# Start of a recurrent decoder kernel: loads on two queues, banks zeroed by products, bias behind the input products

### What is the reference?

```python
def step(carry, inp):                       # 128 steps, batch 16
    h_ssm, h_rnn = carry                    # both zero ahead of step 0
    bxt, dxt, gxt, iht = inp                # x @ Bw.T + Bb, ..., x @ W_ih.T + b_ih
    h_ssm = silu(h_ssm @ A.T + bxt)
    hh = h_rnn @ W_hh.T + b_hh
    r = sigmoid(i_r + h_r); z = sigmoid(i_z + h_z)
    n = tanh(i_n + r * h_n)
    h_rnn = (1 - z) * n + z * h_rnn
    fused = gxt[:, :1] * (h_ssm @ Cw.T + Cb + dxt) + gxt[:, 1:2] * (h_rnn @ proj_w.T + proj_b)
...
x = layernorm(x + recurrent(x))
x = layernorm(x + retention(x, ctx))        # keys and values: ctx @ Wk.T, ctx @ Wv.T
x = layernorm(x + mixture_of_experts(x))    # 8 experts, top 2
```

### What was edited?

The loads of `wih`, `whh` and `bst` are issued by ScalarE, the others stay with SyncE, in another order and with semaphores of their own. The banks RZ and NS are zeroed by products of ones with zeros; six such products to another bank run ahead of them. The input products of tile 0 start the work and the bias is added behind them. In step 0, where the state is zero, the products of the state are replaced by two small products on zeros (the one with `at_w`, which carries a bias, stays), and TensorE waits for `wsplit` behind step 0. ScalarE runs one sigmoid on a column ahead of the first step. On VectorE the bias split comes ahead of the work on `whh`.

```diff
# SyncE
             load_in(0, 0, True)
-            sp.dma_start(whh[:], W_hhT).then_inc(q["w_hh"], 16)
-            sp.dma_start(bz[:], b_rows).then_inc(q["w_hh"], 16)
-            sp.dma_start(wih[:], W_ihT.rearrange("(h p) r -> p h r", p=P)).then_inc(q["w_rec"], 16)
-            sp.dma_start(bst[:], bsel).then_inc(q["w_rec"], 16)
-            sp.dma_start(at_w[:], AbE).then_inc(q["w_rec"], 16)
-            sp.dma_start(bw[:], BwT.rearrange("(h p) r -> p h r", p=P)).then_inc(q["w_rec"], 16)
+            sp.dma_start(bz[:], b_rows).then_inc(q["w_rec"], 16)
+            sp.dma_start(bw[:], BwT.rearrange("(h p) r -> p h r", p=P)).then_inc(q["w_in"], 16)
+            sp.dma_start(at_w[:], AbE).then_inc(q["w_sel"], 16)
             load_in(1, 1, True)
# ScalarE
+            act.dma_start(wih[:], W_ihT.rearrange("(h p) r -> p h r", p=P)).then_inc(q["w_in"], 16)
+            act.dma_start(whh[:], W_hhT).then_inc(q["w_hh"], 16)
+            act.dma_start(bst[:], bsel).then_inc(q["w_sel"], 16)
             act.wait_ge(q["init_v"], INIT_V)
             act.wait_ge(q["init_p"], INIT_P)
-            act.wait_ge(q["w_rec"], 16 * 4)
+            nc.scalar.activation(warm[:], epst[:, 0:1], ACT.Sigmoid)
             iteration(0, False, False)
# TensorE
             def in_a(n, j):
...
-                mm(RZ[j][:, 0:NW], bzq[:, 0:RNN], bst[:, 0:NW], True, False)
-                mm(NS[j][:, 0:NW], bzq[:, 0:RNN], bst[:, NW:2 * NW], True, False)
+                in_bias(j)
                 in_half(j, 0)
+
+            def in_bias(j, start=True):
+                mm(RZ[j][:, 0:NW], bzq[:, 0:RNN], bst[:, 0:NW], start, False)
+                return mm(NS[j][:, 0:NW], bzq[:, 0:RNN], bst[:, NW:2 * NW], start, False)
...
-            def rec(g, j, s):
+            def rec(g, j, s, first=False):
...
+                if first:
+                    pe.wait_ge(q["h2_done"], 1)
+                    pe.wait_ge(q["hs_done"], 1)
+                    mm(RZ[j][0:SSM, NW:NW + B], at_w[:], hsb[pj][:, ps * B:(ps + 1) * B], False, False)
+                    mm(RZ[j][:, 3 * P:3 * P + 16], ones16[:], no[:, 0:16], False, False).then_inc(q["rz_ready"], 1)
+                    mm(NS[j][:, NW:NW + 16], ones16[:], no[:, 0:16], False, False).then_inc(q["ns_ready"], 1)
+                    return
...
-                    rec(g, s // ST, s % ST)
+                    rec(g, s // ST, s % ST, not A and s == 0)
+                    if not A and s == 0:
+                        pe.wait_ge(q["wsplit"], 2)
...
-            pe.wait_ge(q["w_rec"], 16 * 4)
+            no = zero[:].bitcast(F16)[0:3 * 32, :]
+            pe.wait_ge(q["pz_ready"], 2)
+            for i in range(PE_WARM):                 # PE_WARM = 6
+                mm(SC[:], ones16[:], no)
+            for bk in RZ + NS:
+                mm(bk[:], ones16[:], no)
+            pe.wait_ge(q["xin0"], 16)
+            pe.wait_ge(q["w_in"], 32)
+            in_half(0, 0)
+            in_b(0)
+            pe.wait_ge(q["bsplit"], 4)
+            pe.wait_ge(q["w_sel"], 32)
             pe.wait_ge(q["init_v"], INIT_V)
             pe.wait_ge(q["init_p"], INIT_P)
-            pe.wait_ge(q["bsplit"], 4)
-            for j in range(2):
-                mm(RZ[j][:, 3 * P:4 * P], bzq[:, 0:RNN], bst[:, 0:P])
-                mm(NS[j][:, NW:2 * NW], bzq[:, 0:RNN], bst[:, 0:NW])
-            in_a(0, 0)
-            in_b(0)
-            pe.wait_ge(q["wsplit"], 2)
+            in_bias(0, False)
             iteration(0, False, False, True)
# VectorE
+            nc.vector.memset(ones16[:], 1.0).then_inc(q["pz_ready"], 1)
+            nc.vector.memset(zero[:], 0.0).then_inc(q["pz_ready"], 1)
             nc.vector.memset(rzb[:], 0.0).then_inc(q["init_v"], 1)
...
-            dve.wait_ge(q["w_hh"], 32)
+            dve.wait_ge(q["w_rec"], 16)
...
+            dve.wait_ge(q["w_hh"], 16)
             nc.vector.tensor_reduce(hmax[:], whh[:], AX.X, ALU.max, apply_absolute_value=True).then_inc(q["hscale"], 1)
...
```

More of the change, by code:

```diff
@@ L48 @@
 RET_DOWN = 2.0 ** -8
+PE_WARM = 6
 CC = {}
@@ L128, in mk_decoder_kernel @@
         sgb = sb("sgb", [SSM, B])
+        warm = sb("warm", [P, 1])
         arena = [sb(f"arena{i}", [P, 4096]) for i in range(3)]
@@ L260, in mk_decoder_kernel @@
         NW = 2 * ST * B
-        names = ("w_hh w_k w_v w_rec w_fin w_att w_late c_load ctx_load0 ctx_load1 ctx_load2 ctx_load3 xin0 xin1 xfin0 xfin1 xres0 xres1 "
+        names = ("w_hh w_k w_v w_rec w_fin w_att w_late w_in w_sel pz_ready c_load ctx_load0 ctx_load1 ctx_load2 ctx_load3 xin0 xin1 xfin0 xfin1 xres0 xres1 "
                  "init_v init_p hscale wsplit pw_ready bsplit k_mm k_mul k_rot v_mm v_copy wsqs csqs nsum cguard nrm_done inv_done scl_done gcent "
@@ L1321, in _ @@
                 nc.vector.memset(hsb[j][SSM:SSM + 2, :], 1.0).then_inc(q["init_v"], 1)
-            nc.vector.memset(zero[:], 0.0).then_inc(q["init_v"], 1)
             for j in range(2):
                 nc.vector.memset(wsum2[j][:], 0.0).then_inc(q["init_v"], 1)
-            nc.vector.memset(ones16[:], 1.0).then_inc(q["init_v"], 1)
-            dve.wait_ge(q["w_hh"], 32)
+            dve.wait_ge(q["w_rec"], 16)
+            nc.vector.tensor_copy(bzp[:], bz[:]).then_inc(q["bsplit"], 1)
+            dve.wait_ge(q["bsplit"], 1)
+            nc.vector.tensor_tensor(bzr, bz[:], bzp[:], ALU.subtract).then_inc(q["bsplit"], 1)
+            nc.vector.tensor_copy(bzq[0:32, :], bzp[0:32, :])
+            dve.wait_ge(q["bsplit"], 2)
+            nc.vector.tensor_copy(bzq[64:96, :], bzr[64:96, :]).then_inc(q["bsplit"], 1)
+            nc.vector.tensor_copy(bzq[32:64, :], bzr[32:64, :])
+            dve.wait_ge(q["bsplit"], 3)
+            nc.vector.tensor_tensor(bzq[64:96, :], bzr[64:96, :], bzq[64:96, :], ALU.subtract).then_inc(q["bsplit"], 1)
+            dve.wait_ge(q["w_hh"], 16)
             nc.vector.tensor_reduce(hmax[:], whh[:], AX.X, ALU.max, apply_absolute_value=True).then_inc(q["hscale"], 1)
-            nc.vector.tensor_copy(bzp[:], bz[:]).then_inc(q["bsplit"], 1)
             dve.wait_ge(q["hscale"], 1)
             nc.vector.tensor_scalar(hup[:], hmax[:], 1.0 / W_TOP, 1.0, ALU.mult, ALU.max).then_inc(q["hscale"], 1)
-            dve.wait_ge(q["bsplit"], 1)
-            nc.vector.tensor_tensor(bzr, bz[:], bzp[:], ALU.subtract).then_inc(q["bsplit"], 1)
             dve.wait_ge(q["hscale"], 2)
@@ L1339, in _ @@
             nc.vector.tensor_scalar(whp[0][:], whh[:], hdown[:, 0:1], None, ALU.mult).then_inc(q["wsplit"], 1)
[L1340 to L1345, removed]
             dve.wait_ge(q["wsplit"], 1)
@@ L1579, in _ @@
                 last.then_inc(q["var3"], 1)
-INIT_V, INIT_P = 10, 3
+INIT_V, INIT_P = 8, 3
 RT_EXP = (2, 9)
```

### What does the profiler show before the change?

The page is one execution under the profiler, slowest core; times in us unless marked ns, Lnnn a source line. Parts: engine busy times, 40 slices in busy tenths (PEclk is TensorE's granted clock), DMA queues, the critical chain, the costliest instruction groups (busy, mean ns, idle before and its releaser), DMA issues.

```text
span 509.2 us, 13431 instructions
## 1 busy us (share of the span) xinstructions
PE 405.5 (80%) x4676; PEld 312.4 (61%) x4676; DVE 382.2 (75%) x1575; ACT 235.2 (46%) x802; POOL 138.6 (27%) x207
## 2 busy tenths in 40 slices
PE   3979889899998999999999676217999999998000
PEld 3535667687786878778777565214677777776000
DVE  4477878987869879797867837686798888894184
ACT  0455265433233333333323224323988888963053
POOL 0013323211212112131201311044135554313384
PEclk9989989999799999999959789556999999999655
DMA  7970119020110201111011000006435656101482
GB/s 249 307 254 1 33 32 321 13 63 3 32 51 1 81 0 37 45 31 51 0 35 41 23 1 21 24 11 210 151 122 167 211 201 204 43 13 48 130 290 103
DMA packets 38238, 46.49 MB, mean 91 GB/s; under 512 B 4283, under 2 KB 32702, under 8 KB 38202
## 3 DMA queue, kind: packets, MB, share of 16 engines
q1 hardware_dynamic: 35002, 36.62, 22.2%
q0 software_dynamic: 3200, 9.40, 5.8%
HBM read 35.04 MB, written 11.01 MB: 90 GB/s over the span
## 4 chain that ended last, share of the span: by engine, by line
PE 45%; DVE 28%; issue 10%; ACT 9%; DMA 4%; POOL 3%; SPq 0%; ACTq 0%; DVEq 0%; POOLq 0%
PE bank L756 43%; DVE h L1123 3%; DVE mb L1114 3%; DVE ub L1112 3%; ACT arena L674 2%; DVE h L1126 2%; DVE hist L1124 2%; DMA wbuf<-in_w 2%; ACT arena L665 1%; DVE st L1186 1%; DVE vp L1460 1%; DVE tm L1155 1%; DVE mb L1115 1%; PE bank L1037 1%; ACT rzb L550 1%
## 5 line engine op out<-in xcount | busy, mean ns | idle before, releaser
L550 ACT ACTIVATE rzb<-bank 128x32 f32<-128x32 f32 x128 | 25.4, 198 | 99.3 <-PE bank L756 98.2
L756 PE MATMUL bank<-h,whp 128*128 128x32 f16 x1152 | 62.8, 185 | 5.1 <-DVE h L1123 2.6
L1112 DVE TENSOR_TENSOR_SCAN ub<-rzb,bank 128x32 f32<-128x32 f32 x128 | 27.9, 218 | 50.1 <-ACT rzb L550 49.1
L756 PE MATMUL bank<-arena 128*128 128x320 f16 x384 | 56.0, 304 | 1.4 <-DVE arena L1507 1.4
L756 PE MATMUL bank<-arena,kp 128*128 128x320 f16 x384 | 54.5, 299 | 0.0
L756 PEld LDWEIGHTS bank<-h,whp 128*128 128x128 f16 x1152 | 42.3, 97 | 15.4 <-DVE h L1126 3.5
L553 ACT ACTIVATE nb<-ub 128x16 f32<-128x16 f32 x128 | 27.9, 218 | 47.2 <-DVE ub L1112 47.2
L756 PEld LDWEIGHTS bank<-arena 128*128 128x128 f16 x384 | 37.7, 100 | 16.4 <-DVE arena L1507 1.6
L756 PEld LDWEIGHTS bank<-hsb,at_w 66*64 66x64 f32 x256 | 25.9, 140 | 34.7 <-DVE hsb L1118 22.5
L756 PEld LDWEIGHTS bank<-arena,kp 128*128 128x128 f16 x384 | 37.3, 98 | 14.1
L756 PE MATMUL bank<-hsb,at_w 66*64 66x16 f32 x256 | 37.3, 222 | 7.1 <-DVE hsb L1118 6.9
(11 more groups left out here) (206 smaller groups left out, 936.3 us busy)
## 6 DMA issues: line engine op xcount, KB each, us to landing
wbuf<-in_w SPq DMA_DIRECT2D x16, 1024.0 KB, 6.1
ybuf<-zero POOLq DMA_DIRECT2D x8, 512.0 KB, 7.4
wbuf<-ybuf SPq DMA_DIRECT2D x16, 256.0 KB, 5.6
xin_t<-in_xT SPq DMA_DIRECT2D x16, 128.0 KB, 2.3
arena<-in_ctxT SPq DMA_DIRECT2D x4, 512.0 KB, 7.5
xfin_t<-in_xT SPq DMA_DIRECT2D x16, 128.0 KB, 2.2
xres<-in_xtok SPq DMA_DIRECT2D x16, 128.0 KB, 2.1
x_d<-x SPq DMA_DIRECT2D x8, 256.0 KB, 2.3
```

What stands on the lines that cost most here:

```text
L550: nc.scalar.activation(od(rzb[:]), RZ[j][:, s * 2 * B:(s + 1) * 2 * B], ACT.Sigmoid).then_inc(q["r_ready"], 1)
L756: return nc.tensor.matmul(out_, lhsT, rhs, start=start, stop=stop, skip_group_check=True)
L1112: nc.vector.tensor_tensor_scan(ub[:], rzb[:, 0:2 * B], NS[j][:, s * 32:s * 32 + 32], 0.0, ALU.mult, ALU.add).then_inc(q["npre_ready"], 1)
```

### What were the times without the change?

| what | value |
|---|---|
| time, median of 3 runs | 505.45 us (504.99 to 508.36) |
| profiled execution, its own time | 511.01 us |
| its span | 509.2 us |
| PE busy | 405.5 us (80%) |
| DVE busy | 382.2 us (75%) |
| ACT busy | 235.2 us (46%) |
| chain that ended last: PE, DVE, issue, ACT | 45%, 28%, 10%, 9% |
| data moved | 46.49 MB, mean 91 GB/s |

### What did the forecast say?

TensorE's order was taken to bound the first 18 us. With the context block landing at 12.0, the key product would end at 12.0 + 1.96 = 14.0 against 17.40, so 505.45 - 3.4 = 502.0 us, range 499.6 to 505.0.

### Did it help?

About level: a run takes 0.44% less time than it did.

Over 20 runs of each the changed kernel took a median of 504.31 us (501.67 to 507.28) and the kernel before 506.83 us (503.40 to 511.55). The ratio is 0.9956, with a 95% interval of 0.9938 to 0.9974: about 2.2 us less, where 3.4 were forecast. (The 505.45 us ahead of the change are the median of the first three of those runs of before.)

A forecast was written before the change was run, and what follows sets the result against it.

The forecast's parts named there:

- the added products on zeros let it run at the fast figure: First key product on TensorE: with the added zero products it takes 1.96 us instead of 3.76.
- The second term: Speed of the first key product: 1.96 us instead of 3.76, part of the 3.4 us gain.
- The prediction's other branch: First key product stays slow: it ends at 15.8 and the gain is 1.6 us.
- The wait for the context block: Before the first key product: its context block lands at 12.0, so TensorE cannot run the product near 10.
- the forecast's 10: TensorE's own work would let it reach the first key product near 10 us instead of 13.64.
- the four zeroing products and step 0: Start of TensorE's work: four of six products (about 0.8 us) and most of step 0's products leave its way.
- the estimated 2: Input products on TensorE start without the bias, an estimated 2 us earlier.
- the first term of the gain: First key product starts at 12.0, when its context block lands, instead of 13.64.
- hiding it removes nothing by itself: Sigmoid's table load, 1.28 us from 13.88, ends at 15.17 while TensorE still works on the key product; hiding it gains nothing.
- TensorE's order limits the start: First 18 us: the kernel is bound by the order of TensorE's products, with step 1's starting at 17.33 behind the key product.
- the zeroing products leave the path: Start of TensorE's work: four of the six products of 1.23 us, about 0.8, are taken out of its way.
- the earlier start passes on down the recurrence: Everything behind the first key product is a dependent chain, so the 3.4 us gain is kept to the end.

### Why was the prediction wrong?

**The main cause, as the runs show it.** The time falls because TensorE reaches the first key product earlier, at 10.98, 11.71 and 11.95 in three executions of the changed kernel against 13.64 and 13.15 in two of the kernel before: 1.85 us on average. Of this, 1.2 us are the earlier start of TensorE's work on the inputs and the bias, at 6.85, 6.93 and 6.63 instead of 7.93 and 8.06; with the loads put back on one queue it started at 7.44 in one execution, which splits the 1.2 into 0.64 for the second queue and 0.56 for not waiting for the bias split. The rest is the work from there to the key product. Where all of it ran at the slow clock it took 5.71 us before and 5.32 after: four zeroing products fewer save 0.49 and the shorter step 0 saves 0.18, while the input products, now first, take 0.28 longer. The last 0.26 us of the average are the clock levels that these few executions happened to meet. The recurrence is one dependent chain, so the lead passes on: step 16 ends 2.51 us earlier in a pair of executions where step 1 had started 2.65 earlier. A later stretch at half clock can take it back or add to it; at step 48 the mean lead is 1.5 us. The timed gain is 2.2 us (1.3 to 3.1). That the start causes it is borne out by a third kernel, with six more products of zeros: its step 1 starts 4.0 us ahead of the kernel before on average, and it is 3.6 us faster by the times.

**The step that failed: "the added products on zeros let it run at the fast figure", where "it" is the first key product.** The forecast gain of 3.4 us was made up of 1.64 for an earlier start of the key product (12.0 instead of 13.64) and 1.80 for its speed (1.96 us instead of 3.76). The second term is the one that failed. In three executions of the changed kernel the product took 3.76, 1.96 and 3.48 us, 3.07 on average, and in two of the kernel before 3.76 and 1.96, 2.86 on average: no gain. The products of zeros are followed by a pause of 0.9 to 1.5 us for the load of `bw`. In one execution the clock had risen before that pause, at 4.88, and stood at half again from 8.30 to 15.12; in the others it rose only at 10.83 and 15.02. The same kernel thus meets both levels. The Trainium skill says, in the page "TensorE: Matmul & The Clock Gate", Part 1, that the hardware's activity window runs freely and does not restart with a kernel, so that the point of change varies with where the first products fall in it, by ±500 ns from run to run. That it varies, these traces agree; its size here is far larger, with first rises from 4.88 to 15.02 in one kernel whose first product starts at 1.32 or 1.33 each time. With six more products of zeros, which leave no pause, the key product took 1.96 us in both executions, and the ratio of its time to that of the kernel before was 0.9929 (0.9903 to 0.9955). There the clock rose at 6.05 and 6.90, during the added products and later than the ten had ended in the changed kernel (5.40 and 5.77). So the added products both lengthen the work and close the pause, and no run separates the two.

**A term read from one execution.** The 3.76 us of the key product before were taken as the kernel's own. In another execution it ran 1.96 us, so part of the forecast gain was already there without the change. The prediction's other branch, with a key product that stays slow, gave 1.6 us and lay nearer to the 2.2 us measured, but it rested on the same 3.76 and on the same landing of the context block.

**The wait for the context block, taken to land at 12.0.** By the prediction the key product could not run before its context block had landed. The block was issued 1.5 us earlier than before, at 3.65, and landed after 5.9 us instead of 7.2, near 9.6. The key product never waited for it. Its start was set by TensorE's own work, 1 to 2 us later than the forecast's 10: the four zeroing products and step 0 were to save over 0.8 us and saved 0.67, and the input products took 0.28 longer. The input products did start 2.2 us earlier on average, close to the estimated 2, but about 1.0 of that is the zeroing and bias products that no longer stand ahead of them, so it could not be added to their saving in full; TensorE's work on inputs and bias as a whole started 1.2 us earlier. That the first term of the gain came out near its size, 1.85 us against 1.64, was luck.

**The table load: "hiding it removes nothing by itself".** This holds where the key product is slow, as it then ends behind the table load. Where the key product is fast, TensorE waited 0.48 us for step 0's state in the kernel before, and 0.49 us in a kernel with the early sigmoid left out and step 0's products put back. The load took 1.28 us in all these traces. The Trainium skill gives 1283 ns for it (page "ScalarE activation tables: per-element evaluation and per-set limits", section "What a function is on this engine"); the trace agrees.

**What held.** TensorE's order limits the start, the zeroing products leave the path, and the earlier start passes on down the recurrence, as long as both executions run at the same clock. How far later half-clock stretches depend on the change stays open: they fall differently in each execution. Two executions of the kernel with six more products of zeros started step 1 within 0.03 us of each other and were 4.0 us apart at step 54.

### What carries over to other kernels?

A short stretch near the start of a kernel is worth reading in several executions before a duration from it goes into a sum: the same product was 1.96 or 3.76 us here. Products that only prepare TensorE's clock made the key product fast in both executions in which they lasted until the clock rose and reached the first real product without a pause; with ten of them and a pause behind, what they brought depended on the execution. A fixed cost that is hidden under slow work, such as the table load, comes back when that work gets fast.

### What was not expected of the hardware?

The clock's changes move between executions of one kernel: step 1 of the kernel before started 1.73 us apart in two of them. Later stretches at half clock come and go as well. Between 131.2 and 138.0 us the granted clock of the changed kernel was 1.00 in the first and second execution and 0.51 in the third. They had 160, 155 and 91 matmuls in it; the rows are those of the second and the third:

```profile
131.20:138.00 6.80, 6.80 (x155) 6.38 (x155) 5.76 (x33) 2.24 (x14) 0.73 (x2) 1.00 0.12 35
```

```profile
131.20:138.00 6.80, 6.80 (x91) 6.25 (x89) 4.27 (x25) 1.84 (x11) 0.75 (x2) 0.51 0.12 37
```

Around that stretch the third execution fell back from 0.23 us behind the second (step 48) to 2.52 (step 54). The 5.6 us between the fastest and the slowest timed run of the changed kernel are thus of the size that two or three such stretches move. What the timed runs met is not recorded stretch by stretch, so that they cause the spread is not shown.
